# VectorE work spread over expert turns and attention steps, and a first expert tile at a fixed row

**Profile.** One profiled execution on the slowest core, in us unless ns is written; L12 is line 12 of the kernel. 1 busy time (PEld: TensorE's weight loads), 2 busy tenths in 40 slices (PEclk: granted clock), 3 DMA queues, 4 the chain that ended last, 5 costly groups with the idle time before them and its releaser, 6 DMA issues. The chain is left out here.

```text
span 1393.3 us, 39958 instructions
## 1 busy us (share of the span) xinstructions
PE 1250.6 (90%) x12642; PEld 957.4 (69%) x12643; DVE 855.5 (61%) x2710; ACT 496.9 (36%) x1238; POOL 484.4 (35%) x646
## 2 busy tenths in 40 slices
PE   4999999999889999988669999999899769999995
PEld 2666666666548888877346666666566459999995
DVE  3368888887666666665547765766756454444442
ACT  1354554554313333333025443443444212121211
POOL 0114554554550011001564644545521213333332
PEclk9799999999799999999869977988988579999998
DMA  6434444444346678744234332332322413433423
GB/s 145 130 102 148 128 139 147 128 140 136 111 130 194 190 224 244 216 125 138 60 84 97 98 83 77 87 81 76 88 55 72 157 30 78 120 102 102 137 51 79
DMA packets 112458, 164.78 MB, mean 118 GB/s; under 512 B 26272, under 2 KB 93312, under 8 KB 111216
## 3 DMA queue, kind: packets, MB, share of 16 engines
q0 software_dynamic: 22672, 58.41, 15.9%
q1 hardware_dynamic: 46928, 55.50, 13.7%
q10 hardware_dynamic: 42784, 49.97, 11.3%
HBM read 87.82 MB, written 61.64 MB: 107 GB/s over the span
## 5 line engine op out<-in xcount | busy, mean ns | idle before, releaser
L991 DVE TENSOR_REDUCE mx<-banks 112x2 f32<-112x750 f32 x256 | 235.5, 935 | 104.4 <-PE banks L609 98.8
L1763 POOL DMA_INDIRECT xs_d<-xns,idx x160 | 155.2, 970 | 198.7 <-PE banks L631 155.2
L1483 ACT ACTIVATE shared_buf<-banks 125x672 f32<-125x672 f32 x256 | 173.1, 728 | 109.4 <-PE banks L631 109.4
L870 PEld LDWEIGHTS banks<-xT,attn_buf 128*128 128x128 f32 x1408 | 164.4, 194 | 5.0 <-DVE xT L1356 3.4
L870 PE MATMUL banks<-xT,attn_buf 128*128 128x128 f32 x1408 | 164.9, 277 | 2.8 <-DVE xT L1356 2.8
L816 PE MATMUL banks<-xT,staged 128*128 128x128 f32 x1064 | 143.9, 279 | 18.9 <-DVE staged L1367 18.7
L631 PE MATMUL banks<-attn_buf 18*125 18x112 f32 x3072 | 131.9, 306 | 19.6 <-DVE mx L991 18.2
L816 PEld LDWEIGHTS banks<-xT,staged 128*128 128x128 f32 x1064 | 130.8, 194 | 22.6 <-DVE xT L1356 21.8
L1774 POOL DMA_INDIRECT kept<-y_d,yidx x128 | 125.7, 982 | 58.0 <-issue 24.2
L631 PEld LDWEIGHTS banks<-attn_buf 18*125 18x125 f32 x3072 | 107.8, 204 | 47.0 <-issue 24.2
L609 PE MATMUL banks<-attn_buf 17*112 17x375 f32 x1024 | 124.6, 558 | 7.2 <-DVE mx L991 4.0
(11 more groups left out here) (205 smaller groups left out, 1887.4 us busy)
## 6 DMA issues: line engine op xcount, KB each, us to landing
shared_buf<-xs_d SPq DMA_DIRECT2D x136, 128.0 KB, 2.5
y_d<-shared_buf ACTq DMA_DIRECT2D x132, 128.0 KB, 2.6
ringbuf<-in_we SPq DMA_DIRECT2D x6, 2176.0 KB, 8.6
ringbuf<-in_we POOLq DMA_DIRECT2D x32, 384.0 KB, 4.7
attn_buf<-attn_buf SPq DMA_DIRECT2D x128, 93.8 KB
attn_buf<-in_ctxT ACTq DMA_DIRECT2D x26, 375.0 KB
xs_d<-zrow ACTq DMA_DIRECT2D x16, 512.0 KB
y_d<-zrow ACTq DMA_DIRECT2D x16, 512.0 KB
```

Of the source, the lines that this page charges most:

```text
L870: last = pe.matmul(dst, staged[:, u % 2, k * 2 * L.I + c * P:k * 2 * L.I + (c + 1) * P], xT[:, u % 2, k, :], start=(k == 0), stop=(k == KD ...
L991: dve.tensor_reduce(mx[:, i % 2, 2 * p:2 * p + 2], banks[0:Q, 2 * p:2 * p + 2, 0:S], AX.X, ALU.max).then_inc(s_max, 1)
L1483: act.activation(pT[:, slot:slot + 2, :], banks[0:KT, first_bank:first_bank + 2, 0:ST * Q], ACT.Exp, scale=0.25).then_inc(s_exp, 1)
L1763: pool.indirect_dma_start(xs_d[L.number], bass.IndirectOffsetOnAxis(ap=idx[:, b % 2, k:k + 1], axis=0), rows, None).then_inc(s_scat[b % 2] ...
```

**Starting point.**

| what | value |
|---|---|
| median of 3 runs | 1389.78 us (1386.9 to 1397.38) |
| profiled execution | 1394.98 us |
| span of its trace | 1393.3 us |
| TensorE busy | 1250.6 us (90%) |
| VectorE busy | 855.5 us (61%) |
| ScalarE busy | 496.9 us (36%) |
| GpSimd busy | 484.4 us (35%) |
| granted TensorE clock, mean | 0.913 |

**Reference program.**

```python
x = x + L0_xcond(layernorm(x), ctx, ctx, tau, delta)   # softmax((q.k * tau + delta) / 4) v, Wo
x = x + L0_ffn(layernorm(x))   # 64 experts, 8 chosen (grouped sigmoid routing), inner 128, plus a shared expert
x = x + L1_xcond(layernorm(x), ctx, ctx, tau, delta)
x = x + L1_ffn(layernorm(x))   # 8 experts, 2 chosen (softmax routing), inner 704
```

**Patch.**

- The output rows of a batch run in four pieces, each behind every second tile of a turn; the last batch's weights run as three lumps, after turns 4, 8 and 13.
- Both normalisations go from VectorE to GpSimd, right behind the reciprocal deviation.
- In the second layer ScalarE copies the logits out of PSUM, and VectorE reads the copy; before, VectorE read PSUM and freed the bank.
- The sums of gathered rows stand otherwise in the second layer's steps, and in its opening they come ahead of the first maxima. TensorE's opening jobs are reordered to match.
- Expert 0 of the second layer starts at the fixed row 128 of its region, which is zeroed in the first layer. Its first tile is loaded before the tables are made, takes its weights from the ring instead of the staging buffer, and its 11 chunks of gate and up stand around the table matmuls.

```diff
 # opening jobs of TensorE, second layer
-(("XT", 0), ("Q", 0), ("DOWN3", 0), ("ROWS", 0), ("MAX", 0), ("XT", 1), ("Q", 1), ("BO", 0))
+(("XT", 0), ("Q", 0), ("DOWN3", 0), ("BO", 0), ("ROW0", 0), ("XT", 1), ("ROW1", 0), ("MAX", 0), ("Q", 1))
 # second layer's loads
-                sp.wait_ge(s_tabi, 2)
-                rows = table_values(SP, 0, 0, EDGE, L.E * L.region)
                 rows_in(1)
-                for u in range(EDGE):
-                    load_tile(1, u, rows[u])
+                load_tile(1, 0, P)
+                sp.wait_ge(s_tabi, 2)
+                rows = table_values(SP, 0, 1, EDGE - 1, L.E * L.region)
+                for u in range(1, EDGE):
+                    load_tile(1, u, rows[u - 1])
...
 # TensorE, second experts
+                xt(1, 0, 0, bank[6])
+                pe.wait_ge(s_txe[1], 1)
+                pe.wait_ge(s_wfirst[0], 16)
+                chunks(0, ring[1][:, 0], range(4))
+                table_rows()
+                chunks(0, ring[1][:, 0], range(4, 2 * L.whole + 1))
+                pe.wait_ge(s_tabi, 2)
+                pe.wait_ge(s_tabj, 2)
                 col = columns(0, EDGE - 1)
-                xt(1, 0, 0, bank[6])
-                for u in range(EDGE):
-                    body(u, u, col[u - 1] if u else None)
+                xt(1, 1, 1, bank[6])
+                for u in range(1, EDGE):
+                    body(u, u, col[u - 1])
...
 # VectorE, logits and work of a step
-                        dve.wait_ge(mm["LG"], n + 1)
-                        link(after().tensor_reduce(wsum[:, :], bank[7][0:Q, 0:E], AX.X, ALU.max))
-                        link_signal(after().tensor_scalar(sc[:, 0:E], bank[7][0:Q, 0:E], wsum[:, 0:1], None, ALU.subtract), ev["LG"], n + 1)
+                        dve.wait_ge(ev["LG"], n + 1)
+                        link(after().tensor_reduce(wsum[:, :], logits[:, :], AX.X, ALU.max))
+                        link_signal(after().tensor_scalar(sc[:, 0:E], logits[:, :], wsum[:, 0:1], None, ALU.subtract), s_lgs, n - B + 1)
...
-                    WORK = ((("MAX", 0), ("C2", 3), ("R1", -2), ("C3", 3), ("OT", -1)),
-                            (("R2", -2), ("MAX", 0), ("MOM", 3), ("OP", -1)),
-                            (("MOM2", -1), ("RK", -2), ("MAX", 0), ("LN2", -1), ("LN1", 3)),
-                            (("SLOT", -2), ("MAX", 0), ("R3", -2), ("C0", 4), ("W80", -2), ("W81", -2), ("C1", 4), ("R0", -1)))
+                    WORK = ((("MAX", 0), ("C0", 3), ("C1", 3), ("OT", -1)),
+                            (("R1", -2), ("R2", -2), ("MAX", 0), ("C2", 3), ("OP", -1)),
+                            (("MOM2", -1), ("RK", -2), ("MAX", 0), ("C3", 3), ("MOM", 3)),
+                            (("SLOT", -2), ("MAX", 0), ("R3", -2), ("W80", -2), ("W81", -2), ("R0", -1)))
...
 # VectorE, opening of the second layer, second batch
                     shared_rows(3)
-                    first_maxima()
                     for part in range(2, 4):
                         extra(f"C{part}", base + 1, 1, 1)
                     extra("MOM", base + 1, 1, 1)
-                    extra("LN1", base + 1, 1, 1)
+                    bias()
+                    first_maxima()
...
 # VectorE, first experts
-                with dve.Fori(0, B - ROWS_AHEAD) as i:
-                    turn(i)
-                    start(i + SP_ROWS)
-                    output_rows(i + ROWS_AHEAD)
+                def rows_turns(first, count, k):
+                    with dve.Fori(0, count) as i:
+                        start(i + (SP_ROWS + first + k))
+                        turn(i + first, lambda piece: output_rows(i + (first + ROWS_AHEAD), (piece,)))
+                        close()
+                at_turn = 0
+                for k, turns in enumerate((4, 4, 5)):
+                    rows_turns(at_turn, turns, k)
+                    at_turn += turns
+                    start(SP_LAST[k])
+                    weights_of_last(k)
                     close()
-                start(SP_LAST)
-                weights_of_last()
-                close()
...
 # GpSimd
+            def normalise(j, n, b):
+                deviation(j, n)
+                if j:
+                    wait(pool, mm["XT2"], n - 1)
+                    wait(pool, s_xns, n - 1)
+                else:
+                    wait(pool, mm["XT"], n)
+                hold(pool)
+                pool.wait_ge(s_rstd[j], n + 1)
+                dst = xn2[:, b % 2, :] if j else xn[:, :]
+                pool.tensor_scalar(dst, at(resid, b), mv[:, j, 0:1], rstd[:, j:j + 1], ALU.subtract, ALU.mult).then_inc(s_xn2 if j else s_xn, 1)
```

More of the change, by code:

```diff
@@ L165, in build @@
         sg = sb("sg", [Q, EM])
+        logits = sb("logits", [Q, L1.E])
         sc = sb("sc", [Q, EM])
@@ L280, in build @@
         s_xn, s_xn2, s_idx = sem("xn_done"), sem("xn2_done"), sem("slots_done")
-        s_lgx, s_sel = sem("logit_exp"), sem("chosen")
+        s_lgx, s_lgs, s_sel = sem("logit_exp"), sem("logits_shifted"), sem("chosen")
         s_scat = [sem(f"scattered{u}") for u in range(2)]
@@ L292, in build @@
         s_yi = sem("yidx_copied")
-        s_zero = sem("zeros_written")
+        s_zero, s_zero0 = sem("zeros_written"), sem("region_of_expert_0_zeroed")
         s_wl = [[sem(f"w{l}_in{s}") for s in range(L.ring)] for l, L in enumerate(LAYERS)]
@@ L491, in tiles1 @@
                     sp.sem_inc(s_wr[1], 1)
+                rows_in(1)
+                load_tile(1, 0, P)
                 sp.wait_ge(s_tabi, 2)
[L493 to L496 removed]
+                rows = table_values(SP, 0, 1, EDGE - 1, L.E * L.region)
+                for u in range(1, EDGE):
+                    load_tile(1, u, rows[u - 1])
                 sp.wait_ge(s_tabj, 2)
@@ L669, in first @@
                             free = [[(s_sev, 4 * 4 + SEV_CREDIT - 1)], [(s_sev, 4 * 4 + SEV_CREDIT)]]
-                        elif j == "ROWS":
-                            score_rows(n, 0, 0)
-                            score_rows(n, 0, 1)
+                        elif j in ("ROWS", "ROW0", "ROW1"):
+                            if j != "ROW1":
+                                score_rows(n, 0, 0)
+                            if j != "ROW0":
+                                score_rows(n, 0, 1)
                         elif j == "MAX":
@@ L689, in body @@
                     if not in_layer(b, -1):
-                        free[1] = [(s_bo2, l + 1)]
+                        free[1] = [(ev["XT"], n + 2) if l else (s_bo2, l + 1)]
                     elif not in_layer(b, -2):
@@ L768, in attention @@
                 bodies(pe, L, body, first, last)
+                return table_rows
             def shared_up(i, m):
@@ L853, in experts0, with experts1 @@
                                 pe.reg_load(word, packed[0:1, 0, bass.ds(i + 1, 1)])
-            def experts1():
+            def experts1(table_rows):
                 L = L1
-                pe.wait_ge(s_tabi, 2)
-                pe.wait_ge(s_tabj, 2)
                 def columns(first, count):
@@ L865, in gate_up, with chunks @@
                     pe.wait_ge(s_txe[1], t + 1)
-                    pe.wait_ge(s_stage[1], t + 1)
-                    for c in range(2 * L.whole + 1):
+                    pe.wait_ge(s_stage[1], t)
+                    chunks(u, staged[:, u % 2], range(2 * L.whole + 1))
+                def chunks(u, weights, some):
+                    for c in some:
                         dst = chunk(u, c)
                         for k in range(KD):
-                            last = pe.matmul(dst, staged[:, u % 2, k * 2 * L.I + c * P:k * 2 * L.I + (c + 1) * P], xT[:, u % 2, k, :], start=(k == 0), stop=(k == KD - 1))
+                            last = pe.matmul(dst, weights[:, k * 2 * L.I + c * P:k * 2 * L.I + (c + 1) * P], xT[:, u % 2, k, :], start=(k == 0), stop=(k == KD - 1))
                         if c in (7, 2 * L.whole):
@@ L906, in _ @@
             shared()
-            attention(L1)
-            experts1()
+            table_rows = attention(L1)
+            experts1(table_rows)
         @block.vector
@@ L964, in moments @@
                 after()
+                wait(dve, s_xn2 if j else s_xn, n)
                 hold(dve)
                 link_signal(dve.bn_aggr(mv[:, j, :], st6[:, :]), s_var[j], n + 1)
-            def norm(j, n, dst, src, done):
-                dve.wait_ge(s_rstd[j], n + 1)
-                link_signal(after().tensor_scalar(dst, src, mv[:, j, 0:1], rstd[:, j:j + 1], ALU.subtract, ALU.mult), done, n + 1)
             def combine(b, u, part, parts=4):
@@ L1005, in job @@
                         moments(1, n, at(resid, b))
[L1006 to L1009, removed]
                     elif j == "RK":
@@ L1116, in extra @@
                         moments(0, n, at(resid, b))
[L1117 to L1120, removed]
                     else:
@@ L1142, in first @@
                         extra("MOM", base + b, b, b % 2)
-                        if b == 2:
+                        if b == 1:
```

(135 more changed lines are left out.)

9 lines of the change are left out of this document (4 added, 5 removed), and 4 rows, old and new, of the table WORK.

**Estimate beforehand.** The prediction took TensorE, busy for 90% of the span and waiting nearly always for VectorE, to bound the kernel. Its terms summed to 42 us of 1389.78, rounded down for collisions on GpSimd: 1350 us, range 1326 to 1376.

**After the run.** The kernel now needs 2.9% less time.

The changed kernel takes 1349.41 us in the median of 4 runs (1347.95 to 1354.74); the kernel before takes 1388.4 us beside it. The ratio is 0.9713, with a 95% interval of 0.9663 to 0.9763. The forecast was 1350 us.

A forecast was written before the change was run, and what follows sets the result against it.

The forecast's parts named there:

- First experts, output rows spread over a turn: First experts: pieces of about 0.2 us fit between tiles, cutting 18.7 us of waits for staged weights; 14 us back.
- Opening of the second layer: Start of the second layer: gather sums ahead of the first maxima and normalisation on GpSimd bring 12 of 21.4 us.
- Steps of the second layer: Second layer's steps: logits no longer hold the bank for VectorE, two normalisations leave each step; 12 of roughly 33 us.
- Tables of the second layer: Second layer's tables: the 8.9 us wait is only partly filled, since rows must land first; 4 us.
- Normalisation on GpSimd: Moved normalisations go to an engine a third busy; collisions on GpSimd charged about 2 us by rounding to 1350 us.
- way to the other side: GpSimd delivers normalised tiles late, TensorE waits about 2 us in each of 32 steps: about 1410 us; slower by over 1%: 0.04.

**Why the forecast was met, and by what.**

The main cause of the gain is the new order of VectorE's work in the second layer's attention steps. Put alone into the kernel before, with normalisations and logits left as they were, it gave a ratio of 0.9695; the whole change gave 0.9713. In the old order VectorE ran 4.8 us of routing and sums between two row maxima, TensorE stood up to about 1 us twice at the turn of a step, and its clock fell to a mean of 0.66 to 0.79 in six of the thirteen stretches of 20 us from 760 to 1020 us. In the new order the sums stand in the first three quarters of the step, the clock is 1.00 in twelve of the thirteen, and 15 steps take 327.1 us instead of 361.4: the same 4112 matmuls took 336.0 us of TensorE's time and now take 303.4, while its idle time hardly changed (25.4 and 23.7 us). What in a turn brings the clock down is not settled: after four of the ten turns of that kind it stayed up, and the changed kernel's waits for normalised tiles, up to 1.65 us each from 760 to 965 us, mostly left it at 1.00.

The time came out at 1349.41 us against a forecast of 1350, and that it comes so close is luck, since errors on both sides cancel. Between the two traces, 45.1 us apart, the steps brought 22.3 us more than forecast; the first layer lost 13.5 us, where the sum had 2 us for all that collides on GpSimd, and the other three terms brought 5.7 us less:

- First experts, output rows spread over a turn: 14 us forecast, 12.8 measured between the same events of the traces. The waits for staged weights fell from 18.7 to 6.5 us. This step held in mechanism and size.
- Opening of the second layer: 12 us forecast, 10.8 measured. The size held, the reason only in part. The forecast took it from TensorE's waits for normalised tiles, which fell by 3.2 us there (14.3 to 11.1); its waits for row maxima fell by 4.8 (5.2 to 0.4). The wait for the third normalised batch did not shrink (6.46 and 6.36 us), it came 7 us sooner. Put alone into the kernel before, the new order of the steps, by which two sums leave the opening, brought 88.1 to 84.0 us; the rest was not run alone.
- Steps of the second layer: 12 us forecast, measured 34.3, near the 33 that the forecast named for equal rates in both layers and did not count in full. The size failed, and so did the reason given for it, the freed bank and the two normalisations taken from VectorE. With the logits back on VectorE the kernel took 1348.63 us, no loss; with all normalisations back it took 1328.29 us, a gain. What counted was where the sums stand, and it gave back the clock: 32.6 of the 34.3 us are shorter busy time of the same matmuls. The order alone also took 8.7 us off TensorE's idle time; in the whole change the waits for GpSimd's tiles ate most of that, 13.7 us in the steps against 1.7 for VectorE's before.
- Tables of the second layer: 4 us forecast, 0.7 measured. The wait of 8.9 us for the tables became one of 8.6 us for the first tile's rows to land, behind the last scatters. The forecast named that landing and priced it too low.
- Normalisation on GpSimd: about 2 us charged, by rounding the sum up to 1350. One takes 1.24 us there and took 0.41 on VectorE, and TensorE's waits for normalised tiles rose from 21.4 to 40.9 us. With them back on VectorE the kernel took 1328.29 us, 21 us less than the changed one. The forecast's way to the other side named this mechanism, at 2 us in each of 32 steps; it cost 0.6 us in most first-layer steps (21.4 against 20.8), and 10.2 us over the second layer's 15 (327.1 against 316.9). Of the 13.5 us that the first layer lost, 6.8 came back in the trace with its own normalisations on VectorE; most of the rest stands in its last two steps, at a lower clock, and its cause is not shown.

The step of the forecast that failed outright is thus the one on GpSimd: it took the engine's free time (35% busy) for its speed. One normalisation, minimum, median and longest in ns, in the kernel before and in the changed one:

```profile
L970 DVE TENSOR_SCALAR xn<-resid,mv,rstd x64: 403/411/576, 11.3 to 1107.6; 112x256 f32<-112x256 f32 x32, 112x256 f32 x32
```

```profile
L1783 POOL TENSOR_SCALAR xn<-resid,mv,rstd x64: 1228/1235/1520, 11.4 to 1063.3; 112x256 f32<-112x256 f32 x64
```

The Trainium skill ("GPSIMD Engine Reference", section 4.1) has elementwise work on VectorE, with GpSimd at about half its speed for two inputs and near it for one; the trace agrees for a plain copy (0.39 us for 112x256 on GpSimd, 0.42 for 128x256 out of PSUM on VectorE) and differs for the normalisation, one tensor and two scalars per row, at three times VectorE's 0.41 us.

Not settled: why the changed kernel with the old order of the sums takes 1432.38 us, more than the kernel before. With ScalarE's exponential of the routing also at its old place, ahead of the scores' exponentials, it still takes 1416.79 us. The fixed first tile, the opening and the output rows were not run alone; their figures are read from the two traces.

**What to carry to other kernels.**

Where one in-order engine feeds the bottleneck several times in a step, look at the longest run of its other work between two such feeds, not at its busy share: cutting that run from 4.8 to 3.5 us gave about 40 us here while VectorE's share rose. Count a short stop of TensorE with what the clock does after it, by the durations of the same matmuls on either side. Before work moves to an idle engine, price one operation there, and its place in the chain that waits for it.

**What the runs showed of the hardware.**

- GpSimd's normalisation of 112x256 (subtract, multiply, scalars per row) takes 1228 to 1520 ns, VectorE's 403 to 576; a GpSimd copy of that shape takes 386 to 433.
- The last two steps of the first layer took 44.6 us in the changed kernel's trace and 39.4 in that of the run with VectorE reading the logits from PSUM again, though their first layers are the same.
- In the changed kernel with the old order of the sums VectorE's subtraction of 112x8 logits, read from SBUF, had a mean of 794 ns from 740 to 1000 us; in the changed kernel it was 310, and read from PSUM in the kernel before it took 225 to 227. What holds it was not tried.
